# Two fillers of 32 bytes that shift the operands of a split-precision feed-forward in SBUF

### Which function is being tuned?

```python
def ffn(x, w1, w1_scale, w3, w3_scale, w2, w2_scale):
    g = linear_dsv3(xf, w1, w1_scale)      # act_quant then dequant, w * scale per block
    u = linear_dsv3(xf, w3, w3_scale)
    h = jax.nn.silu(g) * u
    return linear_dsv3(h, w2, w2_scale)

x = x + xattn(_layernorm(x), ctx_1024, ctx_1024, 0, mask_SxS2_ff0)
x = x + ffn(_layernorm(x), w1, w1_scale, w3, w3_scale, w2, w2_scale)
```

### What was edited?

Two buffers of 32 bytes in each partition, which nothing reads or writes, are allocated: one between `xn` and `xn_hi`, one between `h` and `h_hi`. All buffers allocated after the first are shifted by 32 bytes, those from `h_hi` on by 64. The instructions are the same.

```diff
         x_tok = sb("x_tok", [P, 2, D])
         xn = sb("xn", [P, OCTS, S])
+
+
+        sb("free_x", [P, 8])
         xn_hi = sb("xn_hi", [P, 2, OCTS, S], F32R)
         xn_lo = sb("xn_lo", [P, 2, OCTS, S], F32R)
...
         tg = sb("tg", [P, S])
         h = sb("h", [P, 2, S])
         zeros = h[:, :, :].rearrange("p k s -> p (k s)").bitcast(mybir.dt.bfloat16)[:, 0:BLOCK]
+        sb("free_h", [P, 8])
         h_hi = sb("h_hi", [P, H_BUFS, S], F32R)
         h_lo = sb("h_lo", [P, H_BUFS, S], F32R)
```

### What does the profiler show before the change?

One profiled execution on the slowest core, in us unless ns is written; L12 is line 12 of the kernel. 1 busy time (PEld: TensorE's weight loads), 2 busy tenths in 40 slices (PEclk: granted clock), 3 DMA queues, 4 the chain that ended last, 5 costly groups with the idle time before them and its releaser, 6 DMA issues.

```text
span 324.7 us, 7458 instructions
## 1 busy us (share of the span) xinstructions
PE 312.7 (96%) x2805; PEld 286.3 (88%) x2805; DVE 198.1 (61%) x400; ACT 190.9 (59%) x533; POOL 182.9 (56%) x226
## 2 busy tenths in 40 slices
PE   7899999999999799999999999999999999999995
PEld 3677888988989798997899998997899999999994
DVE  2768858866878476767767376767765232333322
ACT  2585998888885325658754315658665215666630
POOL 3478999685969513356549402455548414555640
PEclk9999999999999999999999999999999999999999
DMA  5827265465553201132222302132222202323002
GB/s 138 274 39 229 70 192 166 131 203 144 128 133 104 85 2 65 34 99 65 66 67 67 98 2 67 32 99 65 53 81 99 67 32 67 97 78 86 2 0 67
DMA packets 30706, 29.14 MB, mean 90 GB/s; under 512 B 13008, under 2 KB 19536, under 8 KB 30672
## 3 DMA queue, kind: packets, MB, share of 16 engines
q1 hardware_dynamic: 29584, 28.54, 31.1%
q10 hardware_dynamic: 1088, 0.13, 0.3%
HBM read 26.56 MB, written 2.10 MB: 88 GB/s over the span
## 4 chain that ended last, share of the span: by engine, by line
PE 69%; DVE 13%; ACT 11%; issue 3%; DMA 1%; POOL 1%; SPq 0%; DVEq 0%; POOLq 0%; ACTq 0%
PE f_ps L531 13%; PE f_ps L532 12%; PE f_ps L534 12%; ACT w_raw L885 6%; PE f_ps L555 4%; PE f_ps L556 4%; PE f_ps L557 4%; DVE e L718 2%; DVE max L701 2%; DVE e L713 2%; PE s_ps L555 2%; PE s_ps L556 2%; PE s_ps L557 2%; PE s_ps L487 2%; PE s_ps L499 2%
## 5 line engine op out<-in xcount | busy, mean ns | idle before, releaser
L531 PE MATMUL f_ps<-xn_hi,w_hi 128*128 128x256 f32 x448 | 128.5, 288 | 2.5 <-issue 1.6
L532 PE MATMUL f_ps<-xn_hi,w_lo 128*128 128x256 f32 x448 | 126.0, 282 | 0.0
L534 PE MATMUL f_ps<-xn_lo,w_hi 128*128 128x256 f32 x432 | 122.0, 282 | 0.0
L1014 POOL TENSOR_TENSOR w_lo<-w_raw,w_hi 128x512 fp32r<-128x512 f32 x78 | 100.1, 1289 | 35.9 <-DVE w_hi L758 35.4
L885 ACT ACTIVATE w_raw<-w_raw,scl 128x128 f32<-128x128 f32 x344 | 107.0, 390 | 1.3 <-DMA w_raw<-w_dram 1.3
L531 PEld LDWEIGHTS f_ps<-xn_hi,w_hi 128*128 128x128 f32 x448 | 84.8, 189 | 10.0 <-issue 9.2
L532 PEld LDWEIGHTS f_ps<-xn_hi,w_lo 128*128 128x128 f32 x448 | 84.3, 188 | 0.0
L534 PEld LDWEIGHTS f_ps<-xn_lo,w_hi 128*128 128x128 f32 x432 | 81.1, 188 | 0.0
L1046 POOL TENSOR_TENSOR h_lo<-h,h_hi 128x256 fp32r<-128x256 f32 x56 | 41.3, 737 | 68.1 <-ACT h_hi L922 65.8
L735 DVE SCALAR_TENSOR_TENSOR tg<-th,f_ps 128x256 f32<-128x256 f32 x56 | 23.4, 419 | 74.1 <-ACT th L913 74.0
L913 ACT ACTIVATE th<-f_ps 128x256 f32<-128x256 f32 x56 | 21.1, 377 | 52.8 <-PE f_ps L534 48.3
(11 more groups left out here) (137 smaller groups left out, 399.3 us busy)
## 6 DMA issues: line engine op xcount, KB each, us to landing
w_raw<-w_dram SPq DMA_DIRECT2D x87, 256.0 KB, 2.7
xs<-xr_dram SPq DMA_DIRECT2D x8, 256.0 KB, 4.2
out_dram<-xs SPq DMA_DIRECT2D x6, 256.0 KB, 2.2
kt<-kd_dram SPq DMA_DIRECT2D x28, 32.0 KB, 2.6
out_dram<-xs SPq DMA_DIRECT2D x4, 128.0 KB, 1.9
vp<-vd_dram SPq DMA_DIRECT2D x16, 16.0 KB, 2.6
e<-sel_dram SPq DMA_DIRECT2D x2, 64.0 KB, 2.8
e<-mask_dram SPq DMA_DIRECT2D x1, 128.0 KB, 3.9
```

The source lines that it names most:

```text
L531: pe.matmul(dst, w_hi[:, ring, kind, o, :], xn_hi[:, b % 2, o, :], start=(o == 0), stop=False)
L532: pe.matmul(dst, w_lo[:, ring, kind, o, :], xn_hi[:, b % 2, o, :], start=False, stop=False)
L534: last = pe.matmul(dst, w_hi[:, ring, kind, o, :], xn_lo[:, b % 2, o, :], start=False, stop=(o == OCTS - 1))
L1014: pool.tensor_tensor(w_lo[:, slot, kind, :, :], w_raw[:, kind, k % RAW, :, :], w_hi[:, slot, kind, :, :].bitcast(F32), ALU.subtract).then_ ...
```

### What were the times without the change?

| | before |
|---|---|
| time, median of 3 runs | 325.41 us (325.34 to 325.57) |
| profiled execution: its own time / its span | 326.46 us / 324.7 us |
| PE busy | 312.7 us (96%), 2805 matmuls |
| PEld (weight loads) busy | 286.3 us (88%) |
| DVE / ACT / POOL busy | 198.1 / 190.9 / 182.9 us |
| granted TensorE clock | 1.0 (of full speed) |

### What happened to the run time?

About level: a run takes 0.33% less time than it did.

| | before | after |
|---|---|---|
| median time | 325.41 us (325.25 to 325.88, 7 runs) | 324.48 us (324.07 to 324.81, 7 runs) |
| ratio | | 0.9967, 95% interval 0.9957 to 0.9976 |

What follows compares the result with a forecast made beforehand. TensorE was taken as the bound, busy 312.7 of 324.7 us. Moved stream, opposite places in the output projection and shifted weight loads each counted 0, so 325.4 + 0 = 325.4 us, range 323.8 to 328.0 us.

Steps and rivals of the forecast that it cites:

- its likeliest case: Whole kernel: time within 0.2% of the time before, given chance 0.52.
- That TensorE's spacing sets the end: Whole kernel: TensorE busy 312.7 of 324.7 us; 2,016 feed-forward matmuls at 0.120 us, 242 us, all on the path.
- That the up projections would not change: Up projections: streamed operand moves onto a multiple of 64, weights 32 behind; worth 0.
- moving the stream is worth 0: Feed-forward matmuls: both places of the streamed operand already show the same spacing, so moving it gains 0.
- That other halves of 64 bytes are worth nothing to the output projection: Output projection: opposite places, as the up projections have, worth 0, at most 672 x 0.8 ns or 0.5 us.
- That a weight load 32 bytes behind a multiple of 64 costs nothing: Feed-forward weight loads: shown by no row before, but hidden under matmuls, so nothing expected.
- the way in which the kernel was to become slower: Off-64 weight loads cost read time against the stream: spacing grows 1%, adds 2.4 us, 327.8 us; slower given 0.28.
- the side given 20%: Whole kernel: the change makes it faster, chance 0.20.
- That hidden loads cost nothing: Feed-forward: weight loads of 188 and 192 ns overlap the stream under matmuls, so no effect expected.

### Why the prediction held in its time and missed its likeliest case

**The main cause.** While TensorE streams one matmul's activations it loads the next one's weights, and the distance in time from matmul to matmul depends on the distance between the two places in SBUF; modulo 128 bytes sorts all the cases measured. The filler before `h_hi` put the activations of the output projection 32 bytes away from the weights' place, where they had stood 0 away. That took its matmuls from 119.3 to 117.3 ns apart. With this filler alone the kernel took 324.43 us, the whole gain of the change (324.48 us, against 325.4 us before). With the other filler alone, which moves the activations and the weights of the output projection together, it took 325.63 us.

**That TensorE's spacing sets the end: right.** The prediction had 2,016 matmuls 120 ns apart on the path. The last matmul starts 0.88 us earlier, and the median is 0.93 us lower. The same holds for the largest effect measured: with fillers of 64 bytes before the weights and 320 before the hidden activations the last matmul came 4.41 us earlier and the time fell by 4.4 us. The gain doesn't come from ScalarE, VectorE or GpSimd: with the filler before `xn_hi` alone all their buffers but `h_hi` and `h_lo` stand as in the changed kernel, and there is no gain. They do limit how much of it arrives, as told below.

**That the up projections would not change: right, for a reason that was not given.** They measured 119.9 ns before and 119.8 ns after. Both their operands moved by the same 32 bytes, so their distance stayed 352 modulo 512, which is 96 modulo 128. The prediction took this as "moving the stream is worth 0". But with the weights moved another 32 bytes, and the streamed operand not, the up projections fell to 117.6 ns and the kernel to 323.78 us.

**That other halves of 64 bytes are worth nothing to the output projection: this step failed.** The prediction compared two cases of the kernel before: up projections with streamed and loaded operands in different halves of 64 bytes, output projection with both in the same half, both about 120 ns apart. It concluded that the place doesn't count and called the output projection's share 0, at most 0.5 us. The two cases were two slow places of a finer rule, 96 and 0 modulo 128. A kernel that has streamed operands on multiples of 64 and weights 32 behind, but the hidden activations at 96 modulo 128, took 325.88 us, and its output projection 120.0 ns. So the half of 64 bytes was the wrong variable: different halves are fast at 32 and slow at 96, the same half is slow at 0 and fast at 64. The term was 1.3 us on TensorE, of which 0.9 us arrived, where 0 was entered.

**That a weight load 32 bytes behind a multiple of 64 costs nothing: right.** This was the way in which the kernel was to become slower, to 327.8 us. With the filler before `xn_hi` alone the weights are 32 behind and all distances as before. That took 325.63 us against 325.39 us, with an interval of the ratio from 1.0000 to 1.0021 and the spacing unchanged (119.4 and 119.9 ns).

**Why 0.9 and not 1.3 us.** The prediction took TensorE's waits for the other engines as a few us that don't matter. Their sum is small, about 5.6 us by the trace, but they decide what of a faster TensorE arrives. In the first three batches the output projection ends sooner, but the gaps between blocks grow by 0.65 us together, and early in the last batch TensorE is only 0.36 us ahead. The rest of the last batch, which is nearly without gaps, adds 0.52 us. Seven of the gaps, 0.45 us of the growth, end on work of VectorE or ScalarE. Behind four output blocks the next up projection starts 0.147 to 0.148 us after VectorE has finished the gate `tg`, before as after the change, so ending the output block sooner only lengthens the wait. No run made VectorE or ScalarE faster to test this.

**The time.** 325.4 us was forecast and 324.48 us measured, inside the range of 323.8 to 328.0 us. But the change lies beyond 0.2%, on the side given 20%, while 52% went to no change. The effect was small beside the width of the range, so the time came out inside it although the step about the output projection was wrong; that is luck.

**That hidden loads cost nothing: wrong as a general reason.** The loads last 188 to 192 ns and overlap the stream, and the prediction took them for free. In the fastest kernel, moving the streamed operand against them was worth 4 ns of 119 on each output matmul and nearly 3 ns of 120 on each up matmul, 4.4 us on the kernel, at a granted clock of 1.0 in the profiled execution of every one of the eight kernels. The Trainium skill, "SBUF — State Buffer", section "Who interferes with whom", says that TensorE has two read ports, one for the streamed operand and one for the weight loads, and that they are independent. By these words the distance between the two would not be expected to matter; here it does, and the measurement decides. What the two reads share inside the chip was not measured.

### What carries over to other kernels?

Where TensorE is the limit and each matmul has its own weight load, look at the distance between the streamed and the loaded buffer modulo 128 bytes, not at whether each is aligned: here 32 and 64 were 2 to 4 ns per matmul faster than 0 and 96. It costs fillers of 32 to 352 bytes per partition here, and as every later buffer moves, the distance is to be counted for each pair of operands; try the few distances on the chip. Expect the whole of the gain only where TensorE doesn't wait for another engine between blocks. Two cases in one trace that look equal may be two bad ones: they show that these two places cost the same, not that place costs nothing.

### What did the runs show of the hardware that was not expected?

- The spacing of 256-column fp32r matmuls, each with its own 128 x 128 load, followed the distance of the two operands modulo 128 bytes in all sixteen cases (two operands in each of eight kernels): 119.3 to 120.0 ns at 0 and 96, 115.3 to 117.8 ns at 32 and 64. They hold seven distances modulo 512, and 64 stands for 320 alone. Only multiples of 32 bytes, fp32r and this shape were tried.
- Distance isn't all of it. At 64 the output projection ran at 115.3 ns and the up projections at 117.6 ns. With the same distance of 32, the twelve output matmuls of the last batch took 1.40 us in the changed kernel and 1.42 to 1.43 us with the filler before `h_hi` alone. This stays open.
- The rule moves a kernel further than the change did: two fillers of 64 and 320 bytes brought 1.4%, from 325.56 to 321.18 us. Inside the blocks of the first three batches its matmuls gained 4.1 us, of which the gaps between blocks took 1.8 us back.
